# Edge loop of a graph layer: products of four tiles in three wide VectorE operations

## The chip, the cores and the metric

One core of one Trainium2 chip. The metric is the device time of the whole kernel in microseconds; the kernel before takes 1103.76 us, the median of 3 runs (1101.47 to 1103.9).

## The reference, cut to what matters

The layer has 3125 nodes of 256 numbers and 53125 edges. Everything the change touches is the message passing over edges:

```python
y0 = x0 @ lin1_w0 * a * inv_mul                      # (n, 64)
y1 = einsum('nuc,uv->nvc', x1, lin1_w1) * ...        # (n, 64, 3)
h  = silu(edge_scalars @ fc_w1 / sqrt(8)) * 1.679    # (edges, 64)
w  = h @ fc_w2 / 8                                   # (edges, 256) = w_a | w_b | w_c | w_d
xg0, xg1 = y0[edge_src], y1[edge_src]                # gathered rows
mid0 = w_a * xg0 * ea0
mid1 = w_b * einsum('euc,ec->eu', xg1, ea1) / sqrt(3)
mid2 = (w_c * xg0)[:, :, None] * ea1[:, None, :]
mid3 = (w_d * ea0)[:, :, None] * xg1
agg  = segment_sum(concat(mid0..mid3), edge_dst)     # edges are sorted by edge_dst
```

After it come two small linear layers, a linear attention, normalisations and a mixture of 8 experts; the change leaves them alone.

## The kernel before, in words

The edges are cut into tiles of 128, one edge per partition. Two tiles are a group (`GT = 2`), four groups are a turn (`GROUPS_PER_TURN = 4`), and `EDGE_TURNS = 52` turns are run in a hardware loop on every engine. Each engine has its own instruction list, carried out in order, and the engines meet at counting semaphores alone. In one turn:

- GpSimd (POOL) `gather(k)`, line 383: two indirect DMAs per group fetch the 128 rows of `y_dram` of each tile into `xg[:, k]`. There are four such buffers, one per group of the turn. Ahead of `gather(k)` stands a wait until the products of the same group of the turn before are done (`prod_ready`), and one for the indices (`idx_in[k]`).
- SyncE (SP) loads indices (line 307) and edge scalars `es_r` (line 271).
- TensorE (PE) `hidden(s)`, line 1108: one matmul of 512 edges, fc1 times scalars, into PSUM bank s (s = 0, 1: half a turn, four tiles). `weights(k)`, line 1113: four matmuls give `w` of two tiles, into bank 2 + k % 2. `sums(i, k)`, lines 1139 and 1141: the segment sum of two tiles as matmuls of `prod` by a one-hot selection `sel`, into bank 4 + k % 2. Each f32 matmul of the sums shows as two in the trace: 4 of line 1139 and 12 of line 1141 in a group.
- ScalarE (ACT) `silu(s)`, lines 521 and 522: two activations on the hidden bank. `evacuate(i, k)`, lines 515 and 516: two copies take the sums out of PSUM into `stage[:, k % 2]`.
- VectorE (DVE) `one_hot`, line 803; `selection(i, s)`, line 810; `low_part(s)`, line 773: the low part of the hidden values, for the matmuls of `weights`; `products(i, k)`, lines 782 and 786: one operation of 256 columns and two of 384 for the two tiles of a group; `add(i, k)`, line 798: adds the staged sums into `zT`. `add(i, k)` takes what was evacuated three groups earlier in the case of the negative k: -3, -2 and -1 are groups 1, 2 and 3 of the turn before, and 0 is group 0 of this turn.

The order within a turn is written by hand:

- PE before: weights 1, sums 0, hidden 0, weights 2, sums 1, weights 3, hidden 1, sums 2, weights 0 (of the next turn), sums 3.
- DVE before: one_hot, add -3, selection 0, products 0, add -2, low_part 1, products 1, add -1, selection 1, products 2, add 0, low_part 0, products 3.
- ACT, before and after: evacuate 0, silu 0, evacuate 1, silu 1, evacuate 2, evacuate 3.

`weights` waits for `low_part` (semaphore `lo_ready`), `low_part` for `silu` (`silu_done`), `silu` for `hidden` (`h_ready`), `evacuate` for `sums` (`sel_done`), `add` for `evacuate` (`z_evac`), `sums` for `products` (`prod_ready`), and `products` for `weights` (`w_ready`), the gathered rows (`rows_in`) and the sums that last read its buffer.

Of the kernel before, what the change touches and what calls it, by code (L numbers as in the profile page):

```python
# [2 lines left out]

# [6 lines left out]
ALU = mybir.AluOpType  # L34
# [3 lines left out]
P = 128  # L38
# [9 lines left out]
GT = 2  # L48
# [7 lines left out]
STRAY_WIN = 120  # L56
# [48 lines left out]
def bc(ap, axis, n):  # L105

    v = ap.unsqueeze(axis)
    shape = list(v.shape)
    shape[axis] = n
    return v.to_broadcast(shape)  # L110


def program(nc, x, node_a, src, dst, dst_first, ea, es, w_y, w_s, w_z, fc1, fc2, w_qkv, g_pre,
# [7 lines left out]
    with ExitStack() as ctx:  # L121
# [6 lines left out]
        ps = ctx.enter_context(nc.psum_tensor("ps", [P, 8, 512], F32))  # L128
# [35 lines left out]
        region = sb("region", [P, 14200])  # L164
# [20 lines left out]
        qcol = sb("qcol", [P, 2, TB * HEADS])  # L185
        kmx = sb("kmx", [P, 4])

        prod = region[:, 3800:3800 + 2048].rearrange("p (g j c) -> p g j c", g=2, j=GT)
        h_f = region[:, 5900:5900 + 1024].rearrange("p (s c) -> p s c", s=2)
        sel = region[:, 8100:8100 + 8 * 4 * WIN].rearrange("p (s t c w) -> p s t c w", s=2, t=4, c=4)  # L190
        hot = region[:, 8900:8900 + TPT * WIN].rearrange("p (t w) -> p t w", t=TPT)
        stage = region[:, 9200:9200 + 2 * 4 * WIN].rearrange("p (s b w) -> p s b w", s=2, b=4)
        stray_cur = region[:, 9820:9822]
        stray_hot = region[:, 9830:9830 + STRAY_WIN]
        stray_sel = region[:, 9950:9950 + 4 * STRAY_WIN].rearrange("p (c w) -> p c w", c=4)
        idx_sb = sb("idx_sb", [P, GROUPS_PER_TURN, GT], I32)
        flag_i = sb("flag_i", [1, 2], I32)
        flag_f = sb("flag_f", [P, 2])
# [18 lines left out]
        xg = w1_flat[:, 0:TPT * D].rearrange("p (g j c) -> p g j c", g=4, j=GT)  # L217
# [21 lines left out]
        S = {}  # L239
# [13 lines left out]
        rows_in = [sem(f"rows_in{k}") for k in range(4)]  # L253
# [108 lines left out]
        def _(pool):  # L362
# [26 lines left out]
                gather(k)  # L389
            with pool.Fori(1, EDGE_TURNS) as i:  # L390
                for k in range(GROUPS_PER_TURN):
                    pool.wait_ge(S["prod_ready"], i * 4 + (k - 3))
                    pool.sem_inc(S["turn_pool"], 1)
                    pool.wait_ge(idx_in[k], i * 16 + 16)
                    pool.sem_inc(S["turn_pool"], 1)
                    gather(k)
# [36 lines left out]
        def _(act):  # L433
# [75 lines left out]
            def evacuate(i, k):  # L509
                g1 = i * 4 + (k + 1)  # L510
                b = k % 2
                act.wait_ge(S["sel_done"], g1 + 2)
                act.wait_ge(S["added"], g1 + 2)
                bank = ps[:, 4 + b, 0:8 * WIN].rearrange("p (q w) -> p q w", q=8)
                A.copy(stage[0:64, b], bank[0:64, 0:4])  # L515
                A.copy(stage[64:128, b], bank[64:128, 4:8]).then_inc(S["z_evac"], 1)
# [10 lines left out]
            with act.Fori(0, EDGE_TURNS) as i:  # L527
                evacuate(i, 0)
                act.wait_ge(S["h_ready"], i * 2 + 3)
                act.wait_ge(S["w_ready"], i * 4 + 2)  # L530
                silu(0).then_inc(S["silu_done"], 1)
                evacuate(i, 1)
                act.wait_ge(S["h_ready"], i * 2 + 4)
                act.wait_ge(S["w_ready"], i * 4 + 4)
                silu(1).then_inc(S["silu_done"], 1)
                evacuate(i, 2)
                evacuate(i, 3)
# [54 lines left out]
            with act.Fori(0, E // 2) as i:  # L592
                for s in range(2):
# [6 lines left out]
                    for c in range(4):  # L600
                        act.wait_ge(S["yst_ready"], i * 8 + (4 * s + c + 3))
                        act.sem_inc(S["turn_act"], 1)
                        rows = P if c < 3 else LAST_C
# [15 lines left out]
        def _(dve):  # L619
            V = nc.vector  # L620
# [10 lines left out]
            for i in range(NODE_TURNS):  # L631
                dve.wait_ge(x_in[i], 16)
                for j in range(TB):
                    last = V.bn_stats(st[:, i * TB + j, :], resid[:, i * TB + j, :])
            link(last)
            for t in range(NT):
                last = V.bn_aggr(mv_x[:, t, :], st[:, t, :])
# [5 lines left out]
            for k in range(2):  # L643
                last = V.tensor_scalar(wqkv[:, k, :], wqkv[:, k, :], gpre[:, k:k + 1], math.sqrt(D), ALU.mult, ALU.mult)
# [127 lines left out]

                return V.tensor_tensor(h_r[64:128, s, 0:n], h_f[64:128, s, 0:n], h_r[64:128, s, 0:n].bitcast(F32), ALU.subtract)  # L773

            def products(i, k):
                g1 = i * 4 + (k + 1)
                b = k % 2
                dve.wait_ge(rows_in[k], i * (16 * GT) + 16 * GT)
                dve.wait_ge(S["w_ready"], g1)
                dve.wait_ge(S["sel_done"], g1)  # L780
                w = ps[:, 2 + b, :].rearrange("p (j c) -> p j c", j=GT)
                V.tensor_tensor(prod[:, b, :, 0:128].rearrange("p j (a u) -> p j a u", a=2),  # L782
                                w[:, :, 0:128].rearrange("p j (a u) -> p j a u", a=2),
                                bc(xg[:, k, :, 0:64], 2, 2), ALU.mult)
                for j in range(GT):
                    last = V.tensor_tensor(prod[:, b, j, 128:512].rearrange("p (c a u) -> p c a u", c=3, a=2),  # L786
                                           bc(w[:, j, 128:256].rearrange("p (a u) -> p a u", a=2), 1, 3),
                                           bc(xg[:, k, j, 64:256].rearrange("p (c u) -> p c u", c=3), 2, 2), ALU.mult)
                last.then_inc(S["prod_ready"], 1)

            def add(i, k, first=None):
# [14 lines left out]
            def selection(i, s):  # L806
# [3 lines left out]
                V.tensor_tensor(sel[:, s], bc(hot[:, 4 * s:4 * s + 4], 2, 4), bc(ea_sb[:, bass.ds(i * TPT + 4 * s, 4), :], 3, WIN),  # L810
                                ALU.mult).then_inc(S["sel_made"], 1)

            dve.wait_ge(S["silu_done"], 1)
            low_part(0).then_inc(S["lo_ready"], 1)
            dve.sem_inc(S["sel_made"], 1)
            with dve.Fori(0, EDGE_TURNS) as i:
                one_hot(i)
                add(i, -3)
                selection(i, 0)
                products(i, 0)  # L820
                add(i, -2)
                dve.wait_ge(S["silu_done"], i * 2 + 2)
                low_part(1).then_inc(S["lo_ready"], 1)
                products(i, 1)
                add(i, -1)
                selection(i, 1)
                products(i, 2)
                add(i, 0)
                dve.wait_ge(S["silu_done"], i * 2 + 3)
                low_part(0).then_inc(S["lo_ready"], 1)  # L830
                products(i, 3)
            for k in range(-3, 0):
                add(EDGE_TURNS, k, first_i[0:1, EG + k + 3:EG + k + 4])
            dve.wait_ge(S["added"], EG + 4)
# [3 lines left out]
            with dve.If(flag > 0):  # L838
                dve.sem_inc(S["stray_step_dve"], 1)
                with dve.Fori(0, ET) as t:  # L840
# [5 lines left out]
                    w = ps[:, 2, 0:256]  # L846
# [40 lines left out]
            with dve.Fori(0, NODE_TURNS) as i:  # L887
# [20 lines left out]
                for j in range(TB):  # L908
                    last = V.scalar_tensor_tensor(om[:, j, :], om[:, j, :], col[:, 5, j:j + 1], gout_b[:], ALU.mult, ALU.mult)  # L909
# [4 lines left out]
                for j in range(TB):  # L914
                    last = V.bn_stats(cstat[:, j, :], resid[:, bass.ds(i * TB + j, 1), :].rearrange("p a c -> p (a c)"))  # L915
# [106 lines left out]
        def _(pe):  # L1022
            T = nc.tensor
# [74 lines left out]
            T.matmul(ps[:, 4, 0:D], ctx_vk, wout[:], start=True, stop=True).then_inc(S["mixw_ps"], 1)  # L1098
            pe.wait_ge(S["strays_sum"], 1)
            T.matmul(ps[0:1, 6, 0:1], flag_f[:, 0:1], ones[:, 0:1], start=True, stop=True).then_inc(S["flag_ps"], 1)  # L1100
            pe.sem_inc(S["sel_done"], 2)

            def hidden(s, landed, silus):

# [5 lines left out]
            def tile_weights(out, s, c0):  # L1110

                for part in range(2):
                    last = T.matmul(out, h_r[:, s, c0:c0 + P], fc2_r[:, part, :], start=(part == 0), stop=(part == 1))  # L1113
                return last

            def weights(k, lows, free):

                pe.wait_ge(S["lo_ready"], lows)
                if free is not None:
                    pe.wait_ge(S["prod_ready"], free)  # L1120
                for j in range(GT):
                    c0 = (GT * (k % 2) + j) * P
                    last = tile_weights(ps[:, 2 + k % 2, j * 256:(j + 1) * 256], k // 2, c0)
                last.then_inc(S["w_ready"], 1)

            def sums(i, k):

                g1 = i * 4 + (k + 1)
                b = k % 2
                pe.wait_ge(S["prod_ready"], g1)
                pe.wait_ge(S["z_evac"], g1 + 1)
                bank = ps[:, 4 + b, 0:16 * WIN].rearrange("p (r q w) -> p r q w", r=2, q=8)
                for j in range(GT):
                    m = sel[:, k // 2, (k % 2) * GT + j]
                    T.matmul(bank[:, 0, 3:7], prod[:, b, j, 0:P], m, start=(j == 0), stop=False, skip_group_check=True)  # L1139
                    for c in range(1, 4):  # L1140
                        last = T.matmul(bank[:, :, c - 1:8:8 - c], prod[:, b, j, c * P:(c + 1) * P], bc(m[:, 0:c + 1:c], 1, 2),  # L1141
                                        start=False, stop=(j == GT - 1 and c == 3), skip_group_check=True)
                last.then_inc(S["sel_done"], 1)

# [2 lines left out]
            pe.wait_ge(S["flag_ready"], 1)  # L1147
            weights(0, 1, None)
            with pe.Fori(0, EDGE_TURNS) as i:
                weights(1, i * 2 + 1, None)  # L1150
                sums(i, 0)
                hidden(0, i * 32 + 64, i * 2 + 1)
                weights(2, i * 2 + 2, i * 4 + 1)
                sums(i, 1)
                weights(3, i * 2 + 2, i * 4 + 2)
                hidden(1, i * 32 + 64, i * 2 + 2)
                sums(i, 2)
                weights(0, i * 2 + 3, i * 4 + 3)
                sums(i, 3)

            pe.wait_ge(S["flag_ready"], 1)
# [194 lines left out]
```

## Time and profile before

| what | value |
|---|---|
| median of 3 runs | 1103.76 us (1101.47 to 1103.9) |
| span of the profiled execution | 1100.7 us |
| edge loop within it | about 143 to 672 us |
| PE busy | 927.0 us (84%) |
| DVE busy | 674.2 us (61%) |
| POOL busy | 492.1 us (45%) |
| ACT busy | 388.9 us (35%) |

The profile covers one execution; its span is the time from the first to the last profiled instruction, 3.1 us under the median of the runs. In a timeline row the columns are start (us from the span's start), duration in us, engine, line, operation, output<-inputs and shapes, and the count of merged instructions; in brackets stands the idle time before it and what ended it. The shares are means over stages with different limits, so the edge loop has to be read by itself.

### The profile page before, as it was taken

To read this page: it belongs to the slowest core of one execution; us is meant where nothing else is said; L and a number is where in the kernel's file an instruction comes from. 1 tells how busy PE (TensorE), PEld (TensorE's weight loads), DVE (VectorE), ACT (ScalarE), POOL (GpSimd) and SP (SyncE) were. 2 spreads that over 40 slices of the span, in tenths; PEclk is the share of its full clock that TensorE was granted. 3 is DMA by queue.
4 is the path that set the end of the run, shared out by engine and by line. 5 is a ranking of instruction groups with operands and counts; after the bars stand their busy time and mean duration, and the time that the engine had idled before them with its cause. 6 is when DMAs were issued, how large, how long until landed. Compare 5 with 4: busy or idle time off the path is not lost. (4 is left out here: it accounts for less than half of the span.)

```text
span 1100.7 us, 22719 instructions
## 1 busy us (share of the span) xinstructions
PE 927.0 (84%) x5975; PEld 791.0 (72%) x5975; DVE 674.2 (61%) x1582; ACT 388.9 (35%) x981; POOL 492.1 (45%) x481
## 2 busy tenths in 40 slices
PE   1588689999999999999999998996029999999900
PEld 0366579999999999999999997994016666666600
DVE  5865579888888888888888884885201111110046
ACT  0366334444434444444444343455001111111123
POOL 2500247777777777777777771121440000000073
PEclk9799689999999999999999999996559999999955
DMA  8341224444444444444444443001131333331034
GB/s 287 163 169 40 63 66 116 116 118 116 118 116 120 117 119 114 118 118 118 118 116 117 116 122 110 1 2 75 57 117 57 115 117 118 118 118 62 18 104 138
DMA packets 85669, 116.33 MB, mean 106 GB/s; under 512 B 44633, under 2 KB 64402, under 8 KB 83090
## 3 DMA queue, kind: packets, MB, share of 16 engines
q0 software_dynamic: 22800, 68.59, 20.8%
q1 hardware_dynamic: 56242, 40.41, 12.9%
q10 hardware_dynamic: 6608, 7.09, 1.9%
q8 instruction: 10, 0.16, 0.1%
q14 instruction: 9, 0.07, 0.0%
HBM read 94.71 MB, written 21.32 MB: 105 GB/s over the span
## 5 line engine op out<-in xcount | busy, mean ns | idle before, releaser
L383 POOL DMA_INDIRECT w_sb<-y_dram,idx_sb x416 | 399.6, 961 | 212.0 <-issue 93.1
L1141 PE MATMUL ps<-region 128*128 128x96 f32 x2496 | 348.2, 276 | 0.0
L1141 PEld LDWEIGHTS ps<-region 128*128 128x128 f32 x2496 | 313.7, 193 | 0.0
L786 DVE TENSOR_TENSOR region<-ps,w_sb 128x384 f32<-128x384 f32 x416 | 210.6, 548 | 0.0
L1139 PE MATMUL ps<-region 128*128 128x96 f32 x832 | 168.9, 285 | 3.3 <-DVE region L786 2.4
L515 ACT COPY region<-ps 64x96 f32<-64x96 f32 x208 | 48.5, 233 | 288.5 <-PE ps L1141 282.9
L1113 PE MATMUL ps<-fc_r,h_r 128*128 128x256 f32 x836 | 146.9, 298 | 3.2 <-DVE h_r L773 3.2
L1139 PEld LDWEIGHTS ps<-region 128*128 128x128 f32 x832 | 127.5, 191 | 23.7 <-issue 9.0
L428 POOL DMA_INDIRECT region<-ybuf_dram,gath_i x25 | 30.2, 1210 | 242.2 <-DMA ybuf_dram<-zT 234.9
L782 DVE TENSOR_TENSOR region<-ps,w_sb 128x256 f32<-128x256 f32 x208 | 88.4, 425 | 59.6 <-DMA w_sb<-y_dram,idx_sb 54.9
L1113 PEld LDWEIGHTS ps<-fc_r,h_r 128*128 128x128 f32 x836 | 118.1, 192 | 5.9 <-issue 3.6
L598 ACT ACTIVATE zT<-ps,b_sb 128x489 f32<-128x489 f32 x64 | 42.8, 669 | 216.9 <-PE ps L1249 216.9
L1260 PE MATMUL ps<-zT 128*128 128x256 f32 (+1 forms) x512 | 111.9, 379 | 0.0
L1249 PE MATMUL ps<-zT,w_sb 128*128 128x489 f32 x256 | 108.0, 580 | 0.8 <-DVE zT L978 0.8
L1260 PEld LDWEIGHTS ps<-zT 128*128 128x128 f32 (+1 forms) x512 | 94.3, 185 | 15.5 <-issue 0.4
L978 DVE COPY zT<-ps 128x489 f32<-128x489 f32 x16 | 10.0, 664 | 132.8 <-PE ps L1240 132.6
L1249 PEld LDWEIGHTS ps<-zT,w_sb 128*128 128x128 f32 x256 | 49.2, 193 | 55.5 <-issue 55.0
L988 DVE TENSOR_TENSOR zT<-ps,b_sb 128x256 f32<-128x256 f32 (+1 forms) x32 | 13.6, 425 | 107.4 <-PE ps L1260 107.4
L773 DVE TENSOR_TENSOR h_r<-region,h_r 64x512 fp32r<-64x512 f32 x105 | 72.4, 690 | 5.6 <-ACT region L522 2.4
L521 ACT ACTIVATE h_r<-ps 128x512 fp32r<-128x512 f32 x106 | 63.3, 597 | 14.8 <-PE ps L1108 13.4
L522 ACT ACTIVATE region<-ps 64x512 f32<-64x512 f32 x106 | 62.8, 592 | 1.3
L810 DVE TENSOR_TENSOR region<-region,ea_sb 128x384 f32<-128x384 f32 x104 | 57.9, 556 | 5.9 <-PE ps L1141 3.8
(188 smaller groups left out, 950.6 us busy)
## 6 DMA issues: line engine op xcount, KB each, us to landing
w_sb<-in_w SPq DMA_DIRECT2D x8, 1024.0 KB, 4.6
zT<-in_w SPq DMA_DIRECT2D x8, 1024.0 KB, 5.2
es_r<-es_hl SPq DMA_DIRECT2D x212, 32.0 KB
w_sb<-y_dram,idx_sb POOLq DMA_INDIRECT x416
buf_dram<-zT POOLq DMA_DIRECT2D x1, 3912.0 KB, 11.2
es_hl<-zT POOLq DMA_DIRECT2D x2, 1696.0 KB, 7.8
idx_sb<-in_src SPq DMA_DIRECT2D x208, 1.0 KB
resid<-in_x SPq DMA_DIRECT2D x5, 640.0 KB, 10.2
```

The lines of the kernel that those rows point to most:

```text
L383: pool.indirect_dma_start(xg[:, k, j, :], None, y_dram[:], bass.IndirectOffsetOnAxis(ap=idx_sb[:, k, j:j + 1], axis=0)).then_inc(rows_in[k ...
L521: A.activation(h_r[:, s, 0:n], ps[:, s, 0:n], ACT.Silu, scale=ES_SCALE)
L522: return A.activation(h_f[64:128, s, 0:n], ps[64:128, s, 0:n], ACT.Silu, scale=ES_SCALE)
L773: return V.tensor_tensor(h_r[64:128, s, 0:n], h_f[64:128, s, 0:n], h_r[64:128, s, 0:n].bitcast(F32), ALU.subtract)
L782: V.tensor_tensor(prod[:, b, :, 0:128].rearrange("p j (a u) -> p j a u", a=2), w[:, :, 0:128].rearrange("p j (a u) -> p j a u", a=2), bc(x ...
L786: last = V.tensor_tensor(prod[:, b, j, 128:512].rearrange("p (c a u) -> p c a u", c=3, a=2), bc(w[:, j, 128:256].rearrange("p (a u) -> p a ...
L810: V.tensor_tensor(sel[:, s], bc(hot[:, 4 * s:4 * s + 4], 2, 4), bc(ea_sb[:, bass.ds(i * TPT + 4 * s, 4), :], 3, WIN), ALU.mult).then_inc(S ...
L1113: last = T.matmul(out, h_r[:, s, c0:c0 + P], fc2_r[:, part, :], start=(part == 0), stop=(part == 1))
L1139: T.matmul(bank[:, 0, 3:7], prod[:, b, j, 0:P], m, start=(j == 0), stop=False, skip_group_check=True)
L1141: last = T.matmul(bank[:, :, c - 1:8:8 - c], prod[:, b, j, c * P:(c + 1) * P], bc(m[:, 0:c + 1:c], 1, 2), start=False, stop=(j == GT - 1 a ...
L1249: last = T.matmul(ps[:, 2 + (s * FB + f) % 3, 0:CAP], w1_sb[:, s, k, f * P:(f + 1) * P], xbT[:, k, 0:CAP], start=(k == 0), stop=(k == 1))
L1260: last = T.matmul(ps[0:rows, 5 + c % 2, 0:D], hid[:, f, c * P:c * P + rows], w2_sb[:, s, f, :], start=(f == 0), stop=(f == FB - 1))
```

## The change

`products(i, s)` now makes the products of four tiles (half a turn) in three operations: one over all the 128 scalar columns of four tiles (512 columns), and two over the vector columns (768 columns each). `w` of four tiles stands in a pair of PSUM banks: 2 and 3 for s = 0, 6 and 7 for s = 1. `weights(s)` makes the eight matmuls of such a pair in one go. `prod` is doubled to two halves of four tiles. `prod_ready` counts halves and starts at 1, so that `gather(k)` waits for the half that its group lies in; rows are thus given back four tiles at a time. `sel_done` starts at 3. The new orders within a turn:

- PE after: weights 1, sums 0, hidden 0, sums 1, weights 0 (of the next turn), sums 2, hidden 1, sums 3.
- DVE after: one_hot, add -3, selection 0, products 0, add -2, low_part 1, add -1, selection 1, products 1, add 0, low_part 0.

```diff
-        prod = region[:, 3800:3800 + 2048].rearrange("p (g j c) -> p g j c", g=2, j=GT)
+        prod = region[:, 10080:10080 + 4096].rearrange("p (h j c) -> p h j c", h=2, j=2 * GT)
...
-                    pool.wait_ge(S["prod_ready"], i * 4 + (k - 3))
+                    pool.wait_ge(S["prod_ready"], i * 2 + k // 2)
...
             def evacuate(i, k):
-                act.wait_ge(S["sel_done"], g1 + 2)
+                act.wait_ge(S["sel_done"], g1 + 3)
...
                 evacuate(i, 0)
                 act.wait_ge(S["h_ready"], i * 2 + 3)
-                act.wait_ge(S["w_ready"], i * 4 + 2)
+                act.wait_ge(S["w_ready"], i * 2 + 1)
                 silu(0).then_inc(S["silu_done"], 1)
                 evacuate(i, 1)
                 act.wait_ge(S["h_ready"], i * 2 + 4)
-                act.wait_ge(S["w_ready"], i * 4 + 4)
+                act.wait_ge(S["w_ready"], i * 2 + 2)
                 silu(1).then_inc(S["silu_done"], 1)
                 evacuate(i, 2)
                 evacuate(i, 3)
...
-            def products(i, k):
+            def products(i, s):
+                for k in range(2 * s, 2 * s + 2):
+                    dve.wait_ge(rows_in[k], i * (16 * GT) + 16 * GT)
+                dve.wait_ge(S["w_ready"], i * 2 + (s + 1))
+                if s == 0:
+                    dve.wait_ge(S["sel_done"], i * 4 + 1)
+                else:
+                    dve.wait_ge(S["sel_done"], i * 4 + 3)
+                w = ps[:, 2 + 4 * s:4 + 4 * s, :].rearrange("p b (j c) -> p (b j) c", j=GT)
+                rows = xg[:, 2 * s:2 * s + 2].rearrange("p k j c -> p (k j) c")
+                out = prod[:, s]
+                V.tensor_tensor(out[:, :, 0:128].rearrange("p j (a u) -> p j a u", a=2),
                                 w[:, :, 0:128].rearrange("p j (a u) -> p j a u", a=2),
+                                bc(rows[:, :, 0:64], 2, 2), ALU.mult)
+                vec = out[:, :, 128:512].rearrange("p j (c a u) -> p j c a u", c=3, a=2)
+                for a in range(2):
+                    last = V.tensor_tensor(vec[:, :, :, a, :], bc(w[:, :, 128 + a * 64:192 + a * 64], 2, 3),
+                                           rows[:, :, 64:256].rearrange("p j (c u) -> p j c u", c=3), ALU.mult)
                 last.then_inc(S["prod_ready"], 1)
...
                 add(i, -2)
                 dve.wait_ge(S["silu_done"], i * 2 + 2)
                 low_part(1).then_inc(S["lo_ready"], 1)
-                products(i, 1)
                 add(i, -1)
                 selection(i, 1)
-                products(i, 2)
+                products(i, 1)
                 add(i, 0)
                 dve.wait_ge(S["silu_done"], i * 2 + 3)
                 low_part(0).then_inc(S["lo_ready"], 1)
-                products(i, 3)
...
-            def weights(k, lows, free):
+            def weights(s, lows, free):
                 pe.wait_ge(S["lo_ready"], lows)
                 if free is not None:
                     pe.wait_ge(S["prod_ready"], free)
+                for j in range(2 * GT):
+                    last = tile_weights(ps[:, 2 + 4 * s + j // 2, (j % 2) * 256:(j % 2 + 1) * 256], s, j * P)
...
-                pe.wait_ge(S["prod_ready"], g1)
+                pe.wait_ge(S["prod_ready"], i * 2 + (k // 2 + 2))
...
-                weights(1, i * 2 + 1, None)
+                weights(1, i * 2 + 2, i * 2 + 1)
                 sums(i, 0)
                 hidden(0, i * 32 + 64, i * 2 + 1)
-                weights(2, i * 2 + 2, i * 4 + 1)
                 sums(i, 1)
-                weights(3, i * 2 + 2, i * 4 + 2)
+                weights(0, i * 2 + 3, i * 2 + 2)
+                sums(i, 2)
                 hidden(1, i * 32 + 64, i * 2 + 2)
-                sums(i, 2)
-                weights(0, i * 2 + 3, i * 4 + 3)
                 sums(i, 3)
```

## Rows read from the trace of the kernel before

**Rows 1.** Stages: length, busy us of each engine, granted clock, DMA share, GB/s.

```profile
200.00:650.00 450.00, 448.74 (x3662) 427.87 (x3661) 391.05 (x937) 189.74 (x536) 341.49 (x357) 1.00 0.44 117
```

**Rows 2.** Groups by line, 200 to 650 us: count | busy, mean ns | idle before.

```profile
L383 POOL DMA_INDIRECT w_sb<-y_dram,idx_sb x357 | 341.8, 957 | 108.8 <-issue 79.2 <-DMA idx_sb<-in_src 29.5
L782 DVE TENSOR_TENSOR region<-ps,w_sb 128x256 f32<-128x256 f32 x179 | 76.1, 425 | 55.0 <-DMA w_sb<-y_dram,idx_sb 51.7
```

**Rows 3.** Timeline, the one_hot that opens a turn: turns 0, 1, 3, 4 and 51.

```profile
143.37 0.36 DVE L803 TENSOR_TENSOR region<-cst,w_sb 128x192 f32<-128x192 f32 x1
...
155.69 0.35 DVE L803 TENSOR_TENSOR region<-cst,w_sb 128x192 f32<-128x192 f32 x1
...
174.74 0.35 DVE L803 TENSOR_TENSOR region<-cst,w_sb 128x192 f32<-128x192 f32 x1
...
184.26 0.35 DVE L803 TENSOR_TENSOR region<-cst,w_sb 128x192 f32<-128x192 f32 x1
...
658.08 0.35 DVE L803 TENSOR_TENSOR region<-cst,w_sb 128x192 f32<-128x192 f32 x1
```

**Rows 4.** Timeline, TensorE and ScalarE from weights to the evacuation of a group.

```profile
402.92 0.72 PE L1113 MATMUL ps<-fc_r,h_r 128*128 128x256 f32 x4
...
403.47 0.39 PE L1108 MATMUL ps<-es_r,fc_r 128*128 128x512 f32 x1
...
403.71 0.35 PE L1139 MATMUL ps<-region 128*128 128x96 f32 x2
...
403.90 0.60 ACT L521 ACTIVATE h_r<-ps 128x512 fp32r<-128x512 f32 x1 [0.25 <-PE ps L1108]
...
404.51 0.59 ACT L522 ACTIVATE region<-ps 64x512 f32<-64x512 f32 x1
...
405.41 0.72 PE L1113 MATMUL ps<-fc_r,h_r 128*128 128x256 f32 x4
...
405.99 0.46 PE L1139 MATMUL ps<-region 128*128 128x96 f32 x2
...
407.79 0.71 PE L1113 MATMUL ps<-fc_r,h_r 128*128 128x256 f32 x4
...
408.05 0.23 ACT L515 COPY region<-ps 64x96 f32<-64x96 f32 x1 [1.91 <-PE ps L1141]
...
408.29 0.23 ACT L516 COPY region<-ps 64x96 f32<-64x96 f32 x1
```

**Rows 5.** Timeline, VectorE: add, low_part, products of one group, add.

```profile
177.32 0.25 DVE L798 TENSOR_TENSOR zT<-zT,region 128x96 f32 x1
...
177.60 0.69 DVE L773 TENSOR_TENSOR h_r<-region,h_r 64x512 fp32r<-64x512 f32 x1
...
178.32 0.42 DVE L782 TENSOR_TENSOR region<-ps,w_sb 128x256 f32<-128x256 f32 x1
...
178.66 1.01 DVE L786 TENSOR_TENSOR region<-ps,w_sb 128x384 f32<-128x384 f32 x2
...
179.59 0.25 DVE L798 TENSOR_TENSOR zT<-zT,region 128x96 f32 x1
```

**Rows 6.** Timeline, the end of the loop: last evacuation, last add.

```profile
671.52 0.23 ACT L516 COPY region<-ps 64x96 f32<-64x96 f32 x1
671.88 0.26 DVE L798 TENSOR_TENSOR zT<-zT,region 128x96 f32 x1 [2.08 <-ACT region L516]
```

**Rows 7.** Timeline, the last gather, and the products that wait for it.

```profile
664.10 0.95 POOL L383 DMA_INDIRECT w_sb<-y_dram,idx_sb  x1 [0.30 <-issue]
...
667.73 0.42 DVE L782 TENSOR_TENSOR region<-ps,w_sb 128x256 f32<-128x256 f32 x1 [1.09 <-DMA w_sb<-y_dram,idx_sb]
```

**Rows 8.** Stages as in rows 1: one of the node stage, the loop's start.

```profile
75.00:80.00 5.00, 3.75 (x17) 2.73 (x16) 3.69 (x8) 3.06 (x11) 0.00 (x0) 1.00 0.07 26
...
145.00:150.00 5.00, 3.89 (x19) 3.60 (x18) 3.88 (x10) 0.00 (x0) 1.97 (x2) 0.50 0.13 27
```

More of the change, by code:

```diff
@@ L192, in program @@
         stage = region[:, 9200:9200 + 2 * 4 * WIN].rearrange("p (s b w) -> p s b w", s=2, b=4)
-        stray_cur = region[:, 9820:9822]
-        stray_hot = region[:, 9830:9830 + STRAY_WIN]
-        stray_sel = region[:, 9950:9950 + 4 * STRAY_WIN].rearrange("p (c w) -> p c w", c=4)
+        stray_cur = region[:, 3820:3822]
+        stray_hot = region[:, 3830:3830 + STRAY_WIN]
+        stray_sel = region[:, 3950:3950 + 4 * STRAY_WIN].rearrange("p (c w) -> p c w", c=4)
         idx_sb = sb("idx_sb", [P, GROUPS_PER_TURN, GT], I32)
@@ L773, in low_part @@
                 return V.tensor_tensor(h_r[64:128, s, 0:n], h_f[64:128, s, 0:n], h_r[64:128, s, 0:n].bitcast(F32), ALU.subtract)
-            def products(i, k):
[L776 to L782, printed above, removed]
-                                w[:, :, 0:128].rearrange("p j (a u) -> p j a u", a=2),
[L784 to L788, printed above, removed]
+            def products(i, s):
[10 more added lines that the diff above has]
+                V.tensor_tensor(out[:, :, 0:128].rearrange("p j (a u) -> p j a u", a=2),
+                                w[:, :, 0:128].rearrange("p j (a u) -> p j a u", a=2),
+                                bc(rows[:, :, 0:64], 2, 2), ALU.mult)
[3 more added lines that the diff above has]
+                                           rows[:, :, 64:256].rearrange("p j (c u) -> p j c u", c=3), ALU.mult)
                 last.then_inc(S["prod_ready"], 1)
@@ L811, in selection @@
                                 ALU.mult).then_inc(S["sel_made"], 1)
+            dve.sem_inc(S["prod_ready"], 1)
             dve.wait_ge(S["silu_done"], 1)
@@ L1100, in _ @@
             T.matmul(ps[0:1, 6, 0:1], flag_f[:, 0:1], ones[:, 0:1], start=True, stop=True).then_inc(S["flag_ps"], 1)
-            pe.sem_inc(S["sel_done"], 2)
+            pe.sem_inc(S["sel_done"], 3)
             def hidden(s, landed, silus):
@@ L1120, in weights @@
                     pe.wait_ge(S["prod_ready"], free)
-                for j in range(GT):
-                    c0 = (GT * (k % 2) + j) * P
-                    last = tile_weights(ps[:, 2 + k % 2, j * 256:(j + 1) * 256], k // 2, c0)
+                for j in range(2 * GT):
+                    last = tile_weights(ps[:, 2 + 4 * s + j // 2, (j % 2) * 256:(j % 2 + 1) * 256], s, j * P)
                 last.then_inc(S["w_ready"], 1)
@@ L1137, in sums @@
                 for j in range(GT):
-                    m = sel[:, k // 2, (k % 2) * GT + j]
-                    T.matmul(bank[:, 0, 3:7], prod[:, b, j, 0:P], m, start=(j == 0), stop=False, skip_group_check=True)
+                    n = (k % 2) * GT + j
+                    m = sel[:, k // 2, n]
+                    T.matmul(bank[:, 0, 3:7], prod[:, k // 2, n, 0:P], m, start=(j == 0), stop=False, skip_group_check=True)
                     for c in range(1, 4):
-                        last = T.matmul(bank[:, :, c - 1:8:8 - c], prod[:, b, j, c * P:(c + 1) * P], bc(m[:, 0:c + 1:c], 1, 2),
+                        last = T.matmul(bank[:, :, c - 1:8:8 - c], prod[:, k // 2, n, c * P:(c + 1) * P], bc(m[:, 0:c + 1:c], 1, 2),
                                         start=False, stop=(j == GT - 1 and c == 3), skip_group_check=True)
```

## The prediction

> **What bounds the kernel now.** I read the page's busy shares first. The edge loop is half of the span, so I then took it by itself in the table of stages: between 200 and 650 us TensorE shows as busy for 448.74 of 450 us at full clock, and everything else less [rows 1]. That looks like a TensorE bound, but ends of matmuls are modelled, and starts are the better ruler. Weights of two tiles take 0.55 us from their start to the next instruction's, a hidden matmul 0.24, sums 1.70 (403.71 to 405.41) or 1.80 (405.99 to 407.79) [rows 4]; I take 1.74. A turn is four weights, four sums, two hidden: 4 x 0.55 + 4 x 1.74 + 2 x 0.24 = 9.64 us. Yet 50 turns, from the second one_hot to the last, take 502.4 us, 10.05 each [rows 3]. TensorE has slack.
>
> The groups by line say whose the rest is. GpSimd makes 357 gathers in those 450 us: 341.8 busy and 108.8 idle in pieces of 0.30, together 450.6 [rows 2]. By their mean, 1.26 us, eight gathers, one turn's worth, take 10.10. The products wait 51.7 us for gathered rows [rows 2]. Turns 3 to 4, when GpSimd still lives on its lead, take 9.52 us [rows 3]. So the loop is bound by GpSimd's issue of gathers, 10.05 a turn, with TensorE and VectorE close under it.
>
> **VectorE's part of the change.** A 256-column product takes 0.34 us start to start, a group (one such and two of 384) 1.27 [rows 5], so an operation of 384 costs (1.27 - 0.34) / 2 = 0.465. The slope is 0.125 us per 128 columns and the fixed part about 0.09. In place of two groups, 2.54 us, stand one operation of 512 (0.59) and two of 768 (0.84 each): 2.27, or 0.54 us a turn less. The trace has no operation that wide. Columns alone would give 2048 x 0.125 / 128 = 2.00, and each wide operation at the price of the two it replaces, in full durations, 2 x 0.42 + 2 x 1.01 = 2.86. I take 2.3, by the slope of the nearest rows. This gain counts only if VectorE is on the path.
>
> Here a rule of the Trainium skill bears (Perfetto Trace Analysis, "Optimizing Scalar/DVE Operations"): larger operations pay where the engine is saturated, and where it isn't but causes bubbles elsewhere, breaking instructions up may let work finish sooner. It gives about 125 ns of overhead for a VectorE operation on PSUM; six operations fewer a turn would save 0.75 us by that, where the rows give 0.54. The first half would call this change a gain, the second a loss.
>
> **GpSimd's part.** The same eight gathers a turn: nothing is removed. Rows come back later, in fours. A half's four gathers take 3 x 1.25 + 0.95 = 4.7 us, its rows are used 2.7 us after the last one's end (664.10 + 0.95 to 667.73 [rows 7], the longest I saw), the products take 2.35, a hand-off about 0.2: a ring of 9.95 us. It stays under the 10.05. Index loads follow the landing of the gather and are as early as before.
>
> **The new order: a ring through all engines.** Here the cost lies. Weights are made four tiles at a time, so weights 1 needs low_part 1 complete before anything of turn i can go on, on an in-order TensorE, and hidden 1 has moved behind sums 2. I followed each wait from weights 0 of one turn back to weights 0 of the next. In order, with the step to each successor:
>
> - PE weights 0 (eight matmuls, 2 x 0.55) 1.10, then in order sums 2, 1.74, then hidden 1; its result starts silu 1 after 0.43 (403.47 to 403.90) [rows 4]
> - ACT silu 1, two activations, 1.21; only behind it, by ACT's order, evacuate 2, 0.47 [rows 4]
> - DVE add -2 of the next turn waits for that evacuation: hand-off 0.13 [rows 6], add 0.28, low_part 1 0.69 [rows 5]
> - PE weights 1 waits for that: hand-off as above 0.13, then 1.10; sums 0 and its result to ACT 2.06 (405.99 to 408.05) [rows 4]
> - ACT evacuate 0, 0.47, in order silu 0, 1.21 [rows 4]
> - DVE low_part 0, 0.69, hand-off 0.13, and weights 0 again.
>
> Sum: 1.10 + 1.74 + 0.43 + 1.21 + 0.47 + 0.13 + 0.28 + 0.69 + 0.13 + 1.10 + 2.06 + 0.47 + 1.21 + 0.69 + 0.13 = 11.84 us, once per turn. Before, hidden 1 stood ahead of sums 2, and weights were asked for two tiles at a time; no ring was then longer than the 9.52 of turn 3 [rows 3].
>
> What lies beside the ring: count from weights 0. Products 0 wait for its end (about 1.4), end at 3.7; the add -2 comes at 5.1, so 1.4 is slack. Products 1 start after weights 1 (7.6), end at 9.9; add 0 fits in before low_part 0 at 11.0: slack 0.8. Even at the upper price of 2.86 products stay hidden, and at the lower one nothing is won. Gathers of half 0 are released at 3.8 and their rows are there by 3.8 + 0.2 + 4.7 + 2.7 = 11.4, wanted at 13.2. Per turn TensorE works 9.6, GpSimd 10.05, VectorE at most 9.52 - 0.54 = 8.98 (its turn of before at the latest, less the saving). All are under 11.84.
>
> So 50 turns take 592.0 instead of 502.4: +89.6 us. The first turn I leave at its 12.3 [rows 3]: both forms run it at the low clock, 0.50 [rows 8]. The tail: before, from the last one_hot to the end of the last add, 658.08 to 672.14, 14.1 us [rows 3, 6]. After, the last turn's weights 0 start 11.9 after it, and sums 2, hidden 1, sums 3, evacuate 3, add follow: 11.9 + 1.10 + 1.74 + 0.24 + 2.06 + 0.47 + 0.13 + 0.26 = 17.9, +3.8. Together +93.4. The span goes from 1100.7 to 1194.1; the median of the runs lies 3.1 over the profiled span, so I forecast 1197 us.
>
> **Bounds of the ring.** Low: weights in eights at the issue pace of their matmuls rather than twice four, hand-offs near nothing, sums 1.70: about 0.6 less, 11.2, so 1166. High: sums 1.80 in both legs, weights 0.58 per four (405.41 to 405.99 [rows 4]), VectorE hand-offs of 0.25: 0.5 more, 12.3, so 1221.
>
> **Rivals.**
> The clock falls. TensorE would be busy 9.64 of 11.84 us, 81%, with three pauses of about 1 us each. In the node stage it was busy 3.75 of 5 us, 75%, with the clock at 1.00; at the loop's start, 3.89 of 5 at 0.50 after a quieter stretch, from which it rose [rows 8]. That speaks for a clock that holds at 2.4 GHz. If it fell to 1.2, the PE legs of the ring (1.10 + 1.74 + 1.10 + 2.06, nearly 6) would double and a turn take 17.8, or 19.3 by TensorE's own work. One turn in ten would add some 35 us: 1230; all of them some 370. The Trainium skill (TensorE: Matmul & The Clock Gate, Part 1) has the clock halve after idleness; its rule would bring this case only if the pauses were long. 7%.
>
> The ring doesn't close, and GpSimd stays the bound: some leg that I hold for serial has its input a turn earlier, and the rest is below 10.05. The loop then runs at GpSimd's 10.05 as now, and only the tail may add up to 3.8: 1104 to 1107. Less than 1.8 us of the legs would have to be missing. For it: VectorE's relief, and that the loop without GpSimd's limit ran at 9.52. Against it: each leg is a wait or an order in the text of the loop. 6%, of which two thirds within 0.3% of before.
>
> Faster: the ring doesn't close, and GpSimd, which then passes every second wait at once, keeps 8 x 1.25 = 10.0 instead of 10.05 to 10.10: 50 x 0.05 to 0.10, 3 to 5 us, 1099 to 1101. No VectorE saving can show beyond that. It decides only where the ring is below 10.0. 3%.
>
> Part of the ring opens (for instance silu 1 is not late, as it would be with hidden 1 ahead of sums 2, about 1.3 us a turn): 1130. 4%.
>
> **How the numbers follow.** Forecast with its own range, 1166 to 1221: 80%. With the slow clock in a few turns above and the partly open ring below, I give 1160 to 1235. A difference of about 0.3%, 3 us, is what a measurement here can tell from none. Faster 3%, same 4%, slower 93% (80 + 7 + 4 + 2).
>
> **What would show it.** One_hot to one_hot 11.8 us instead of 10.05; GpSimd idle before gathers for products (about 1.7 us a turn); TensorE idle before line 1113 for low_part, twice a turn about 1 us; VectorE idle before the add that follows products 0, for the copies, and before low_part 0, for the activations; line 782 no longer waiting for gathered rows; wide products near 0.69 and 0.94 us in duration. If VectorE idles for rows instead, or GpSimd still runs gapless, the ring is wrong.

## The result, and the profile after

The changed kernel takes 1194.6 us, the median of 4 runs (1193.96 to 1197.88), against 1103.83 us before (the median of 4 by then): 1.083 times as long, 95% interval 1.0814 to 1.085, or 91 us more. The forecast was 1197 us. The span of the profiled execution is 1193.0 us, where 1194.1 was worked out. The forecast is 2.4 us high.

The stage table of the kernel after, 200 to 650 us, with the columns of [rows 1]:

```profile
200.00:650.00 450.00, 378.53 (x3113) 363.03 (x3112) 323.76 (x570) 161.41 (x456) 288.79 (x304) 1.00 0.38 100
```

Its groups by line in the same stretch, with the columns of [rows 2]:

```profile
L359 POOL DMA_INDIRECT w_sb<-y_dram,idx_sb x304 | 289.4, 952 | 161.3 <-DVE region L768 82.2 <-issue 79.1
L768 DVE TENSOR_TENSOR region<-ps,w_sb 128x768 f32<-128x768 f32 x152 | 137.7, 947 | 0.0
L1093 PE MATMUL ps<-fc_r,h_r 128*128 128x256 f32 x608 | 92.3, 294 | 71.5 <-DVE h_r L749 71.5
...
L749 DVE TENSOR_TENSOR h_r<-region,h_r 64x512 fp32r<-64x512 f32 x76 | 52.4, 689 | 32.1 <-ACT region L498 30.9
L763 DVE TENSOR_TENSOR region<-ps,w_sb 128x512 f32<-128x512 f32 x76 | 52.2, 687 | 24.8 <-PE ps L1093 24.2 <-DMA w_sb<-y_dram,idx_sb 0.7
L779 DVE TENSOR_TENSOR zT<-zT,region 128x96 f32 x152 | 39.0, 257 | 67.2 <-ACT region L492 45.8 <-issue 17.5
```

No engine is full any more. TensorE is down from 448.7 to 378.5 us of 450, with the clock still at 1.00. GpSimd makes 304 gathers where it made 357, and waits 82 us for products (line 768), for which it never waited in these 450 us before [rows 2]. The products wait 0.7 us for gathered rows where they waited 51.7 [rows 2]. In their place stands a wait of each engine for another: weights (1093) for low_part (749), low_part for the activations (498), the add (779) for the copies (492). That is what a ring of waits looks like in a profile: everyone is late for someone, and no engine is full.

One turn of the kernel after, from the timeline (start, duration, engine, line):

```profile
440.28 0.69 DVE L749 TENSOR_TENSOR h_r<-region,h_r 64x512 fp32r<-64x512 f32 x1 [0.81 <-ACT region L498]
...
441.00 0.36 DVE L784 TENSOR_TENSOR region<-cst,w_sb 128x192 f32<-128x192 f32 x1
...
441.02 1.22 PE L1093 MATMUL ps<-fc_r,h_r 128*128 128x256 f32 x8 [0.57 <-DVE h_r L749]
...
442.08 0.35 PE L1119 MATMUL ps<-region 128*128 128x96 f32 x2
...
443.78 0.48 PE L1088 MATMUL ps<-es_r,fc_r 128*128 128x512 f32 x1
...
444.37 0.60 ACT L497 ACTIVATE h_r<-ps 128x512 fp32r<-128x512 f32 x1 [3.41 <-PE ps L1088]
...
445.60 0.23 ACT L491 COPY region<-ps 64x96 f32<-64x96 f32 x1
...
446.21 0.26 DVE L779 TENSOR_TENSOR zT<-zT,region 128x96 f32 x1 [1.21 <-ACT region L492]
...
446.50 0.69 DVE L749 TENSOR_TENSOR h_r<-region,h_r 64x512 fp32r<-64x512 f32 x1
...
447.32 1.22 PE L1093 MATMUL ps<-fc_r,h_r 128*128 128x256 f32 x8 [1.31 <-DVE h_r L749]
...
448.38 0.35 PE L1119 MATMUL ps<-region 128*128 128x96 f32 x2
...
450.41 0.23 ACT L491 COPY region<-ps 64x96 f32<-64x96 f32 x1 [3.83 <-PE ps L1121]
...
450.91 0.60 ACT L497 ACTIVATE h_r<-ps 128x512 fp32r<-128x512 f32 x1
...
452.14 0.69 DVE L749 TENSOR_TENSOR h_r<-region,h_r 64x512 fp32r<-64x512 f32 x1 [0.82 <-ACT region L498]
```

Read it as the list in the forecast: weights 0 at 441.02, sums 2 at 442.08, hidden 1 at 443.78, silu 1 at 444.37, evacuate 2 at 445.60, the add at 446.21, low_part 1 at 446.50, weights 1 at 447.32, sums 0 at 448.38, evacuate 0 at 450.41, silu 0 at 450.91, low_part 0 at 452.14; the low_part 0 of the turn before stands at 440.28. 452.14 - 440.28 = 11.86 us, against 10.05 before [rows 3]. No products and no gather stand in the chain.

### The profile page after: what moved, and what is told of

The parts are those of the page before. It is cut to its first block and busy times, and to the rows that moved or that the text cites. A ratio compares the mean times of both kernels' runs of the same rounds, so it can differ in the third digit from the quotient of the medians.

```text
span 1193.0 us, 22209 instructions
## 1 busy us (share of the span) xinstructions
PE 923.5 (77%) x5979; PEld 790.0 (66%) x5979; DVE 660.8 (55%) x1270; ACT 388.9 (33%) x981; POOL 488.2 (41%) x481
## 5 line engine op out<-in xcount | busy, mean ns | idle before, releaser
L1121 PE MATMUL ps<-region 128*128 128x96 f32 x2496 | 347.2, 275 | 0.0
L1121 PEld LDWEIGHTS ps<-region 128*128 128x128 f32 x2496 | 312.6, 192 | 0.0
L1093 PE MATMUL ps<-fc_r,h_r 128*128 128x256 f32 x840 | 129.1, 297 | 103.3 <-DVE h_r L749 103.3
L768 DVE TENSOR_TENSOR region<-ps,w_sb 128x768 f32<-128x768 f32 x208 | 188.4, 947 | 0.0
L1093 PEld LDWEIGHTS ps<-fc_r,h_r 128*128 128x128 f32 x840 | 107.6, 191 | 120.6 <-issue 82.3
L1119 PE MATMUL ps<-region 128*128 128x96 f32 x832 | 154.5, 267 | 0.0
L1119 PEld LDWEIGHTS ps<-region 128*128 128x128 f32 x832 | 134.9, 191 | 4.4
L779 DVE TENSOR_TENSOR zT<-zT,region 128x96 f32 x211 | 54.2, 257 | 96.9 <-ACT region L492 67.5
L763 DVE TENSOR_TENSOR region<-ps,w_sb 128x512 f32<-128x512 f32 x104 | 71.5, 687 | 35.4 <-PE ps L1093 34.8
```

What stands on the lines that cost most here:

```text
L763: V.tensor_tensor(out[:, :, 0:128].rearrange("p j (a u) -> p j a u", a=2), w[:, :, 0:128].rearrange("p j (a u) -> p j a u", a=2), bc(rows[ ...
L768: last = V.tensor_tensor(vec[:, :, :, a, :], bc(w[:, :, 128 + a * 64:192 + a * 64], 2, 3), rows[:, :, 64:256].rearrange("p j (c u) -> p j ...
L779: V.tensor_tensor(z, z, stage[:, k % 2], ALU.add).then_inc(S["added"], 1)
L1119: T.matmul(bank[:, 0, 3:7], prod[:, k // 2, n, 0:P], m, start=(j == 0), stop=False, skip_group_check=True)
L1121: last = T.matmul(bank[:, :, c - 1:8:8 - c], prod[:, k // 2, n, c * P:(c + 1) * P], bc(m[:, 0:c + 1:c], 1, 2), start=False, stop=(j == GT ...
```

## The experiments

Each is an edit of the kernel after, of the kernel before, or (the last one) of another experiment. The turn (one_hot to one_hot, in the profiled execution) is the number to compare, since it holds neither the start nor the end of the loop. The kernel before was measured again beside each set of experiments, at 1103.29, 1101.52 and 1101.91 us; ratios are to these.

**Hidden 1 ahead of sums 2**, in the kernel after:

```diff
+                hidden(1, i * 32 + 64, i * 2 + 2)
                 sums(i, 2)
-                hidden(1, i * 32 + 64, i * 2 + 2)
```

> The kernel after with one line moved: hidden 1 stands ahead of sums 2 on TensorE again. Ring theory: from the start of sums 2 to the end of evacuate 2 it was 1.70 + 0.59 + 1.23 + 0.48 = 4.0 us; now evacuate 2 waits for sums 2 itself, 2.03 + 0.48 = 2.5, behind a hidden matmul of 0.24. So the turn falls by some 1.2 us, from 11.86 to 10.6 to 10.7, and the time to 1133 to 1137 us. Rival (the wide operations, or w in pairs of banks, make the turn long): 1195 us as it is. Rival (rows given back in fours hold GpSimd): 1195 as well, as no gather is moved.

Measured: 1144.18 us (1132.1, 1144.18 and 1149.12), 7 us over the expected range. The turn fell from 11.86 to 10.58 us (one_hots, timeline):

```profile
614.65 0.36 DVE L784 TENSOR_TENSOR region<-cst,w_sb 128x192 f32<-128x192 f32 x1
625.23 0.36 DVE L784 TENSOR_TENSOR region<-cst,w_sb 128x192 f32<-128x192 f32 x1
```

The turn is the ring's number (10.6 to 10.7 expected). The profiled execution took 1132.1 us; why the two others took 12 and 17 us more is open; their mean granted clock was 0.917 where the profiled one had 0.925. Moving one matmul of 0.24 us gives back half to two thirds of the loss, with all wide operations, the pairs of banks and the rows given back in fours in place: both rivals fall.

**Low_part 1 ahead of add -2**, in the kernel after:

```diff
+                dve.wait_ge(S["silu_done"], i * 2 + 2)
+                low_part(1).then_inc(S["lo_ready"], 1)
                 add(i, -2)
-                dve.wait_ge(S["silu_done"], i * 2 + 2)
-                low_part(1).then_inc(S["lo_ready"], 1)
```

> The kernel after with low_part 1 ahead of add -2 on VectorE. Ring theory: low_part 1 then waits for silu 1 alone, and evacuate 2 (0.48), the hand-off (0.13) and the add (0.29) leave the ring: 11.86 - 0.9 = 11.0 us a turn, 1150 to 1153 us. Rivals (wide operations, late rows): 1195 us, since the same operations run and the rows are given back at the same point.

Measured: 1153.04 us (1152.13 to 1164.86), and the turn:

```profile
618.70 0.36 DVE L784 TENSOR_TENSOR region<-cst,w_sb 128x192 f32<-128x192 f32 x1
629.66 0.36 DVE L784 TENSOR_TENSOR region<-cst,w_sb 128x192 f32<-128x192 f32 x1
```

10.96 us where 11.0 was expected. The leg evacuate, hand-off, add was on the path, to its last tenth.

**Evacuate 2 ahead of silu 1** on ScalarE, in the kernel after:

```diff
                 evacuate(i, 1)
+                evacuate(i, 2)
                 act.wait_ge(S["h_ready"], i * 2 + 4)
                 act.wait_ge(S["w_ready"], i * 2 + 2)
                 silu(1).then_inc(S["silu_done"], 1)
-                evacuate(i, 2)
```

> The kernel after with evacuate 2 ahead of silu 1 on ScalarE. Ring theory: from the start of sums 2 to the start of low_part 1 it was 1.70 + 0.59 + 1.23 + 0.48 + 0.13 + 0.29 = 4.42 us; now evacuate 2 runs from 2.03 to 2.51 and silu 1 from there to 3.74, so low_part 1 can start at 3.8: the turn falls by 0.5 to 0.65 us to 11.2 to 11.4, and the time to 1162 to 1170 us. Rival (silu is early enough and only the matmuls' order matters): 1195 us as it is.

Measured: 1163.65 us (1159.23 to 1172.79); the turn is 11.14, a little under the range given:

```profile
402.10 0.36 DVE L784 TENSOR_TENSOR region<-cst,w_sb 128x192 f32<-128x192 f32 x1
413.24 0.36 DVE L784 TENSOR_TENSOR region<-cst,w_sb 128x192 f32<-128x192 f32 x1
```

Three legs, on TensorE, VectorE and ScalarE, each give back in the turn about what they were priced at.

**Narrow products**, in the kernel after: the three wide operations of a half as two of 256 and four of 384 columns, waits and order unchanged:

```diff
-                V.tensor_tensor(out[:, :, 0:128]...   # 512 columns
-                for a in range(2):
-                    last = V.tensor_tensor(vec[:, :, :, a, :]...   # 768 columns
+                for g in (0, 2):
+                    V.tensor_tensor(out[:, g:g + 2, 0:128]...   # 256 columns
+                    for j in range(g, g + 2):
+                        last = V.tensor_tensor(out[:, j, 128:512]...   # 384 columns
```

> The kernel after with the products of a half made by six narrow operations (two of 256 columns, four of 384), all else as it is. Ring theory: products 0 and 1 get 0.2 to 0.3 us longer and have 0.8 us and more of slack, so the turn stays at 11.86 and the time within 0.3% of 1194.6 us. Rival (the wide operations are what costs): clearly under 1190 us. Rival (VectorE is the bound and the wide operations helped it): 52 x 0.5, about 1220 us.

Measured: 1196.83 us (1195.91 to 1200.6), 2.2 us over the kernel after and within the expected 0.3%. VectorE's products of one half, and two one_hots:

```profile
400.73 0.42 DVE L764 TENSOR_TENSOR region<-ps,w_sb 128x256 f32<-128x256 f32 x1 [0.67 <-PE ps L1094]
401.07 1.01 DVE L768 TENSOR_TENSOR region<-ps,w_sb 128x384 f32<-128x384 f32 x2
402.00 0.41 DVE L764 TENSOR_TENSOR region<-ps,w_sb 128x256 f32<-128x256 f32 x1
402.33 1.01 DVE L768 TENSOR_TENSOR region<-ps,w_sb 128x384 f32<-128x384 f32 x2
...
404.84 0.36 DVE L785 TENSOR_TENSOR region<-cst,w_sb 128x192 f32<-128x192 f32 x1
...
416.71 0.36 DVE L785 TENSOR_TENSOR region<-cst,w_sb 128x192 f32<-128x192 f32 x1
```

The turn is 11.87. Half a turn's products take 2.6 us here (400.73 to 403.34) against 2.4 in the kernel after (0.60 to the second operation, then 1.81), and the loop doesn't notice. In this loop the wide operations neither cost nor gain time.

**The ring opened on both engines**, in the kernel after, orders alone:

```diff
+                hidden(0, i * 32 + 64, i * 2 + 1)
                 weights(1, i * 2 + 2, i * 2 + 1)
                 sums(i, 0)
-                hidden(0, i * 32 + 64, i * 2 + 1)
                 sums(i, 1)
+                hidden(1, i * 32 + 64, i * 2 + 2)
                 weights(0, i * 2 + 3, i * 2 + 2)
                 sums(i, 2)
-                hidden(1, i * 32 + 64, i * 2 + 2)
                 sums(i, 3)
...
-                evacuate(i, 0)
                 act.wait_ge(S["h_ready"], i * 2 + 3)
                 act.wait_ge(S["w_ready"], i * 2 + 1)
                 silu(0).then_inc(S["silu_done"], 1)
+                evacuate(i, 0)
```

> The kernel after with only orders changed: TensorE runs hidden 0, weights 1, sums 0, sums 1, hidden 1, weights 0, sums 2, sums 3, and ScalarE runs silu 0 ahead of evacuate 0. Ring theory: no ring over 10.05 us is left, GpSimd's issue of gathers sets the turn again, and the time is 1100 to 1108 us, as before the change, with GpSimd's idle pieces back at 0.30 us. Rival (rows given back in fours): GpSimd waits for products again and the time stays well over 1110 us. Rival (wide operations cost): over 1110 us with VectorE as the late engine.

Measured: 1115.8 us (1113.84 to 1116.67), 1.0114 times the time before (1.0092 to 1.0137). 79 of the 91 us are back. Ordinary turns take 9.8 to 10.4 us (median 10.17), and GpSimd's idle pieces are 0.30 again but for a few, so its issue is the bound once more. The expected range was missed by 8 us. They lie in three turns of the 52, of 13.40, 12.27 and 14.45 us; here is the first, GpSimd, VectorE and TensorE (timeline):

```profile
281.88 0.95 POOL L359 DMA_INDIRECT w_sb<-y_dram,idx_sb  x1 [0.30 <-issue]
284.92 0.94 POOL L359 DMA_INDIRECT w_sb<-y_dram,idx_sb  x1 [2.09 <-issue]
286.17 1.44 POOL L359 DMA_INDIRECT w_sb<-y_dram,idx_sb  x1 [0.31 <-DVE region L768]
...
290.69 0.69 DVE L763 TENSOR_TENSOR region<-ps,w_sb 128x512 f32<-128x512 f32 x1 [2.73 <-DMA w_sb<-y_dram,idx_sb]
...
294.05 1.22 PE L1093 MATMUL ps<-fc_r,h_r 128*128 128x256 f32 x8 [2.19 <-DVE h_r L749]
```

GpSimd rests 2.09 us between two gathers of one group, where no wait stands, the products then wait 2.73 us for rows, and TensorE 2.19 us for low_part. After that the granted clock is 0.50, from 295.4 to 298.8 (columns as in [rows 1]):

```profile
295.50:298.70 3.20, 3.20 (x17) 3.20 (x17) 2.42 (x3) 0.18 (x1) 2.59 (x3) 0.50 0.45 116
```

The third long turn is the same, with a clock of 0.50 from 571.9 to 578.7; in the second, the shortest, the clock stays at 1.00. The three pauses are 5.4 us longer than three usual ones; the three turns exceed the ordinary ones by 9.6 us. The rest I put down to late rows and the low clock, which were not tested apart. By the forecast's sum the gather's ring, with rows given back in fours, is 9.95 us of a turn of 10.1, so there is little to absorb such a pause.

**Rows given back in fours, alone**, in the kernel before:

```diff
-                    pool.wait_ge(S["prod_ready"], i * 4 + (k - 3))
+                    pool.wait_ge(S["prod_ready"], i * 4 + 2 * (k // 2) - 2)
```

> The kernel before with one wait changed: a gather waits until the products of both groups of its half are done, so rows are given back four tiles at a time; all else as before. Ring theory (the change's cost lies in the waits between low_part, weights, sums and the copies): the gather's own ring is about 10 us, the turn stays at 10.05 but for turns in which rows land late; GpSimd's long pauses before gathers 113, 221 and 329 that the changed forms show may appear, 2 to 4 us each: 1103 to 1113 us. Rival (rows given back late are what made the change slow): clearly over 1130 us.

Measured: 1105.92 us, 1.0034 times before (1.0021 to 1.0048): 4 us. Here too GpSimd's pause comes at its 113th to 114th gather of the loop:

```profile
283.71 0.95 POOL L383 DMA_INDIRECT w_sb<-y_dram,idx_sb  x1 [0.32 <-issue]
285.72 0.94 POOL L383 DMA_INDIRECT w_sb<-y_dram,idx_sb  x1 [1.06 <-issue]
```

Three turns are 0.5 to 0.9 us longer, less than the 2 to 4 us that were expected; and of the quick turns that open the loop, at 9.5 us, only one is left where there were four. Those two things account for the 3.7 us by which the 50 turns are longer (506.0 for 502.4). This part of the change costs little by itself.

**Hidden 1 late, alone**, in the kernel before:

```diff
                 weights(3, i * 2 + 2, i * 4 + 2)
-                hidden(1, i * 32 + 64, i * 2 + 2)
                 sums(i, 2)
+                hidden(1, i * 32 + 64, i * 2 + 2)
```

> The kernel before with hidden 1 behind sums 2 on TensorE, as in the change; all else as before. With weights asked for two tiles at a time the turn's other waits leave room, and GpSimd's issue still sets the turn: 1103 us, within 0.4%. Rival (the late hidden matmul alone, without weights in eights, makes the long turn): 1130 us and more.

Measured: 1101.63 us against 1101.52 (0.9988 to 1.0009): nothing. The late hidden matmul costs 1.3 us a turn where the weights of four tiles are made in one go, and nothing where they are made for two. It is not the whole of the loss: with it moved back in the kernel after, the turn was still 10.58, and 10.17 with the orders of the opened form. So this order costs time only together with the larger pieces, and the larger pieces cost time only with the orders that they stood in.

**Eight row buffers**, in the kernel before: `xg` gets four more buffers in free parts of `region`; GpSimd, VectorE and SyncE run two turns per pass.

```diff
-            with pool.Fori(1, EDGE_TURNS) as i:
-                for k in range(GROUPS_PER_TURN):
-                    pool.wait_ge(S["prod_ready"], i * 4 + (k - 3))
+            with pool.Fori(1, EDGE_TURNS // 2) as i:
+                for k in range(2 * GROUPS_PER_TURN):
+                    pool.wait_ge(S["prod_ready"], i * 8 + (k - 7))
```

> The kernel before with eight buffers for gathered rows in place of four (two turns per pass of the loop on GpSimd, VectorE and SyncE), so that GpSimd gathers eight groups ahead of the loop instead of pausing from 128 to 147 us. If GpSimd's issue is what bounds the kernel before, four groups' gathers, 8 x 1.26 = 10 us, go into that pause: 1092 to 1095 us. If TensorE or VectorE were the bound, the time would stay at 1103 us.

Measured: 1120.34 us (1119.92 to 1120.61), 1.0165 times before (1.0151 to 1.0179), slower. The last add starts 3.7 us earlier than before (668.20 for 671.88); about 11 turns ran under GpSimd's pace instead of 5. Where the rest of the ten went stands in the trace: the products that free the first buffer end at 144.8, but GpSimd's next gather waits for its indices until 152.93.

```profile
152.93 0.94 POOL L388 DMA_INDIRECT w_sb<-y_dram,idx_sb  x1 [14.05 <-DMA idx_sb<-in_src]
```

SyncE loads the indices in order behind waits for `h_ready`, and issues these at 150.55. In the kernel before, GpSimd resumed at 147.49, 5.4 us earlier, but with eight gathers (10.1 us) more still to make. That puts the form 4.7 us ahead, and its last gather starts 3.65 us ahead (660.45 for 664.10). The loss lies after the loop, where no line was edited: 450 us for 428.6. TensorE after the first row of fillers, in the form with eight buffers:

```profile
697.01 0.65 PE L1206 MATMUL ps<-mix_w,zT 128*128 128x256 f32 x2
700.42 1.02 PE L1220 MATMUL ps<-gatew,region 128*128 128x8 f32 x4 [2.76 <-ACT region L586]
```

And two stretches of its stage table, before and after that pause (columns as in [rows 1]):

```profile
692.00:696.00 4.00, 4.00 (x21) 3.46 (x20) 3.47 (x12) 3.59 (x9) 0.00 (x0) 1.00 0.01 2
...
704.00:708.00 4.00, 4.00 (x18) 3.78 (x17) 2.72 (x12) 0.87 (x2) 0.00 (x0) 0.50 0.00 0
```

The granted clock is 1.00 ahead of the pause and 0.50 behind it.

**Eight row buffers and more fillers**, in the form with eight buffers:

```diff
-                    keep_busy(22 if i == 0 else 12, 5, 256)
+                    keep_busy(29 if i == 0 else 14, 5, 256)
```

> The form with eight row buffers, with more filler matmuls after the edge loop (29 for 22 in the first step, 14 for 12 in the later ones). In the form with eight buffers the loop ended 3.7 us earlier by the span, but TensorE then stood idle for 2.76 us behind the first filler and ran the next 80 us at a granted clock of 0.50 to 0.90 where the kernel before had 1.00, and the stretch after the loop took 450 us for 428.6. If that idle piece is what lost the clock, seven more fillers (0.44 us each) cover it, the stretch goes back to about 430 us, and the time is 1097 to 1100 us, below the kernel before. If the clock is lost for another reason: 1120 us again.

Measured: 1113.49 us (1112.46 to 1115.16), still 1.0107 times before. The expectation failed in part: the first pause is gone, but the clock falls behind the next one, 1.10 us at 720.34:

```profile
705.00:715.00 10.00, 10.00 (x71) 9.41 (x70) 7.01 (x23) 5.38 (x13) 0.00 (x0) 1.00 0.01 2
...
725.00:735.00 10.00, 10.00 (x41) 9.28 (x41) 2.25 (x13) 2.02 (x6) 0.00 (x0) 0.50 0.01 2
```

In both forms with eight buffers ScalarE waits 3.1 us for VectorE at the head of each of these steps where it waited 0.4 before. The traces show where that comes from. The kernel before, then the form with more fillers (timeline):

```profile
702.95 0.17 DVE L904 TENSOR_TENSOR col<-col,mv 128x5 f32<-128x5 f32 x1
703.07 2.89 POOL L416 TENSOR_TENSOR resid<-resid,region 128x1280 f32 x1 [12.86 <-ACT region L561]
703.39 2.60 DVE L906 TENSOR_SCALAR col<-col 128x5 f32<-128x5 f32 x1 [0.27 <-ACT col L565]
...
699.70 2.89 POOL L423 TENSOR_TENSOR resid<-resid,region 128x1280 f32 x1 [12.89 <-ACT region L568]
699.81 2.80 DVE L914 TENSOR_TENSOR col<-col,mv 128x5 f32<-128x5 f32 x1
```

Once per step GpSimd adds 1280 columns, in 2.89 us. A VectorE operation on five columns, 0.17 us by itself, that starts meanwhile lasts until GpSimd is done. In the kernel before that operation is the one behind what ScalarE waits for (line 906). With eight buffers GpSimd starts 0.1 us ahead of line 914, the same operation as line 904 before, and ScalarE waits for just that one. The step grows from 15.1 to 17.2 us (703.07 to 718.16 before, 699.70 to 716.88 here), so fillers could not bring the whole time back. Why the two engines meet 0.2 us otherwise is open. No form that I ran beats the kernel before.

## Why the prediction was right

**The bound before.** That GpSimd's issue sets the turn was read from gathers times their interval. It is supported by the opened form, which lands on the same 10.1 us with gapless gathers, and by the kernel before with hidden 1 late, which has room for a worse order. The form with eight buffers, meant to prove it, gained 3.7 us in the loop where 10 were expected. That expectation of mine was wrong: it left out that the index loads come too late, which by GpSimd's own count leaves 4.7.

**The ring.** 11.84 us forecast, 11.86 measured. Leg by leg, several were off and cancelled. Too short: the hidden matmul's result reached ScalarE after 0.59 us, not 0.43 (443.78 to 444.37). I had taken the row of one that follows weights; in the kernel before with hidden 1 late, where it follows sums, it took 0.51 (404.89 to 405.40), and the other 0.08 is unexplained. Too long: weights in eights took 1.06, not 1.10, twice (441.02 to 442.08); sums to hidden 1.70, not 1.74; sums 0 to ScalarE 2.03, not 2.06; low_part 0 with its hand-off 0.74, not 0.82 (440.28 to 441.02). That the sum is right to 0.02 is in part luck; that it is right to 0.3 is not. A slip in the second rival changes none of this: for the ring not to bind, at least 1.8 us of its legs had to be missing, not less.

**Products and rows beside the ring.** Slack of 1.4 and 0.8 us was forecast. VectorE's waits for the copies and the activations, 1.21 and 0.81 us, are that slack, and narrow products didn't change the turn. The wide operations cost 0.687 and 0.947 us in duration, 0.69 and 0.94 forecast; the slope of two narrower rows carries that far. From start to start a half's products took 2.4 us, not 2.3, and the same in narrow operations 2.6: the saving is 0.4 us a turn, not 0.54.

**The gather's ring.** 9.95 us and "under 10.05" was right for ordinary turns, but a margin of 0.1 us is none. In the opened form pauses, late rows and the low clock behind them cost 10 us in three turns. Had the ring of waits not been there, the forecast of the second rival, 1104 to 1107, would have missed these: that form took 1116.

**The ends.** +3.8 us of tail forecast; from the last one_hot to the end of the last add it is 749.27 to 767.41, 18.1 for 14.1: +4.1. The first turn took 12.8 us (143.53 to 156.36), not 12.3. The forecast left the rest of the kernel as it was; from the end of the last add on it took 425.6 us for 428.6. In its first 28 us the mean granted clock was 1.00, where the kernel before had 0.94; whether that is all of it was not tested. So the loop came out 1.9 us longer than forecast and the rest 3.0 shorter, which is luck. The step from span to median was 1.6 us, where 3.1 was taken over from the kernel before.

**The clock** held at 1.00 with TensorE busy 84% of the stretch, as the row of the node stage at 75% suggested [rows 8]. TensorE waited for low_part twice a turn, 0.57 and 1.31 us, not three times for about 1 us.

**The two halves of one rule.** By the Trainium skill (Perfetto Trace Analysis, "Optimizing Scalar/DVE Operations") grouping can improve throughput where the engine is saturated. The trace agrees: VectorE was not the bound, six operations fewer a turn gained 0.2 us on its path per half, and nothing in the time. By the same section of the Trainium skill breaking instructions up may help where an engine that isn't saturated holds up others. Here it brought nothing (1196.83 us), since no step of the ring waited for the products.

## What to carry to other kernels

Where engines run in order and meet at semaphores, list for every changed order the waits from one instruction back to itself a turn later, and add their legs; if the sum exceeds the busiest engine's turn, that ring is the new bound, however idle all look. Making work in larger pieces lengthens such rings, and an order that was harmless with small pieces (hidden 1 late, 1101.63 us) isn't then: take the pieces and the order together. And a resource ring that is only 1% shorter than the turn will show every hiccup of its engine.

## What the runs showed of the hardware that I had not expected

GpSimd rested between two gathers at fixed places: in the kernel after for about 2.1 us, ahead of gathers 113, 221 and 329 (counted from 0), 108 apart, with no wait there; the first of them, by the timeline of the kernel after:

```profile
303.78 0.94 POOL L359 DMA_INDIRECT w_sb<-y_dram,idx_sb  x1 [1.18 <-issue]
306.88 0.94 POOL L359 DMA_INDIRECT w_sb<-y_dram,idx_sb  x1 [2.15 <-issue]
```

The same three gathers pause in every form whose rows come back in fours (for 1.5 to 2.2 us in the kernel after and its forms, for 0.9 to 1.1 in the kernel before with that one wait changed), and in none whose rows come back in twos. The place is tied to the count of gathers; what it is, and why the forms with the finer return don't show it, was not settled.

A VectorE operation of five columns lasted 2.6 to 2.8 us instead of 0.17 when it started during GpSimd's addition of 128x1280, and ended with it. Which operation was caught hung on 0.2 us, and a ScalarE wait of 3.1 us instead of 0.4 hung on that.

A pause of 2.76 us on TensorE, with the clock at 1.00 ahead of it, was followed by a stretch at 0.50 in a stage that no line of the edit touched. In the opened form the same followed a pause of 2.19 us. Fillers that fit one timing don't fit another.
